# Expert outputs weighted on leaving PSUM and added to the result by accumulating indirect DMAs, in place of a table that is stored, loaded and summed

### What does this kernel compute?

```python
h = h + _L0_ffn_ref(_layernorm(h, axis=-1), ...)   # the MoE, added to its own input h
...
pos = (jnp.cumsum(one_hot, axis=0) - one_hot)[jnp.arange(N * K), flat_e].astype(jnp.int32)
keep = pos < cap
w_k = jnp.where(keep, flat_w, 0.0)
sum_w = jnp.zeros((N,), xf.dtype).at[tok].add(w_k)
w_norm = w_k / (sum_w[tok] + 1e-09)
slot = flat_e * cap + pos
slot_safe = jnp.where(keep, slot, E * cap)
expert_in = jnp.zeros((E * cap, d)).at[slot_safe].set(xf[tok], mode='drop').reshape(E, cap, d)
h = jax.nn.gelu(jnp.einsum('ecd,edf->ecf', expert_in, W1) + b1[:, None, :], approximate=False)
expert_out = (jnp.einsum('ecf,efd->ecd', h, W2) + b2[:, None, :]).reshape(E * cap, d)
contrib = expert_out[jnp.where(keep, slot, 0)]
y = jnp.zeros((N, d)).at[tok].add(contrib * w_norm[:, None])
```

### What was edited?

`x_rows` gets two more columns, the two weights of the token. VectorE reads them back with an expert's rows, selects the weight that belongs to this expert, and multiplies an expert's output by it after the bias add. The output is now one row-major tensor with 640 spare rows behind the tokens; `tok` is stored into it while the rows are being scattered, and GpSimd adds each expert's rows to it with indirect DMAs that accumulate. Empty slots, which were out of bounds before and skipped, now go to the spare rows. The zeroing of `y_tok`, its loads, the weighted sum and the final stores are gone.

```diff
-    FAR = 4 * T
+    XC = D + 4
...
-    x_rows = nc.dram_tensor("x_rows", [ROWS, D + 2], F32, kind="Internal").ap()
-    y_tok = nc.dram_tensor("y_tok", [TOPK * T, D], F32, kind="Internal").ap()
+    x_rows = nc.dram_tensor("x_rows", [ROWS, XC], F32, kind="Internal").ap()
...
-        is_second = sb("is_second", [P, ST])
+        spare = sb("spare", [P, ST])
...
+        share = [sb(f"share{i}", [P, ST]) for i in range(2)]
+        weight = [sb(f"weight{i}", [P, ST]) for i in range(2)]
...
-            sp.dma_start(y_tok.rearrange("(p n) d -> p (n d)", p=P), zero[:, 0:TOPK * T * D // P]).then_inc(zeroed, 16)
+            sp.dma_start(out[T:T + ST * P, :].rearrange("(t p) d -> p t d", p=P),
+                         zero[:, 0:ST * D].rearrange("p (t d) -> p t d", d=D)).then_inc(zeroed, 16)
...
+            for g in range(NG):
+                sp.wait_ge(tok_done, g + 1)
+                js = slice(TPG * g, TPG * (g + 1))
+                sp.dma_start(out_v[:, js, :], tok[:, js, :]).then_inc(out_stored, 16)
...
-            for g in (0, NG - 1, *range(1, NG - 1)):
-                js = slice(TPG * g, TPG * (g + 1))
-                for k in range(TOPK):
-                    sp.dma_start(picked[k][:, js, :], y_v[:, k, js, :]).then_inc(got[g], 16)
-            for g in range(NG):
-                if g < NG - 1:
-                    sp.wait_ge(out_ready, TPG * (g + 1))
-                else:
-                    sp.wait_ge(out_last, 1)
-                js = slice(TPG * g, TPG * (g + 1))
-                sp.dma_start(out[:, js, :], out_sb[:, js, :]).then_inc(out_stored, 16)
...
+            v.iota(spare[:, :], [[P, ST]], T + 1, 1, allow_small_or_imprecise_dtypes=True)
...
-            v.iota(z2[:, :, D], [[P, NT]], -FAR, 1, allow_small_or_imprecise_dtypes=True).then_inc(origin_ready, 1)
+            v.iota(z2[:, :, D], [[P, NT]], 1, 1, allow_small_or_imprecise_dtypes=True).then_inc(origin_ready, 1)
...
+            pool.wait_ge(out_stored, 16 * NG)
             for e in range(NE):
...
                         pool.wait_ge(out_copied, OUT_RING + 2 * e + (t > 0) + 1)
-                    v.indirect_dma_start(y_tok, bass.IndirectOffsetOnAxis(ap=dest_i[e % 2][:, t:t + 1], axis=0),
-                                         ob[e % 2][:, t, :], None, bounds_check=TOPK * T - 1, oob_is_err=False)\
-                        .then_inc(rows_out, 16)
-
-            js = slice(TPG * (NG - 1), NT)
-            pool.wait_ge(weighted, 1)
-            own.link(v.tensor_tensor(out_sb[:, js, :], tok[:, js, :], picked[0][:, js, :], ALU.add))
-            pool.wait_ge(weighted, 2)
-            v.tensor_tensor(out_sb[:, js, :], out_sb[:, js, :], picked[1][:, js, :], ALU.add).then_inc(out_last, 1)
+                    v.indirect_dma_start(out, bass.IndirectOffsetOnAxis(ap=dest_i[e % 2][:, t:t + 1], axis=0),
+                                         ob[e % 2][:, t, :], None, bounds_check=T + ST * P - 1,
+                                         compute_op=ALU.add).then_inc(rows_out, 16)
...
-
-            act.wait_ge(got[NG - 1], 16 * TOPK)
-            for k in range(TOPK):
-                for j in range(TPG * (NG - 1), NT):
-                    last = v.activation(picked[k][:, j, :], picked[k][:, j, :], ACT.Copy, scale=wk[:, k, j:j + 1])
-                last.then_inc(weighted, 1)
...
                 own.link(v.tensor_tensor(posk[:, :, js], posk[:, :, js], slotk[:, :, js], ALU.add))
-                v.tensor_copy(into[:, :, js], posk[:, :, js]).then_inc(idx_made, 1)
+                v.tensor_copy(into[:, :, js], posk[:, :, js])
                 own.link(v.tensor_tensor(wk[:, :, js], wk[:, :, js], keep[:, :, js], ALU.mult))
...
                 for k in range(TOPK):
-                    own.link(v.tensor_tensor(wk[:, k, js], wk[:, k, js], inverse, ALU.mult))
+                    last = v.tensor_tensor(z2[:, js, D + 2 + k], wk[:, k, js], inverse, ALU.mult)
+                last.then_inc(idx_made, 1)
...
                 dve.wait_ge(outputs_free, e + 1)
-                v.tensor_scalar(is_second[:, :], xb[i][:, :, D + 1], iota_e[:, bass.ds(e, 1)], float(T),
-                                ALU.not_equal, ALU.mult).then_inc(second_ready, 1)
-                dve.wait_ge(second_ready, e + 1)
-                v.scalar_tensor_tensor(dest[:, :], xb[i][:, :, D], float(FAR), is_second[:, :], ALU.add, ALU.add)\
-                    .then_inc(dest_sum, 1)
-                dve.wait_ge(dest_sum, e + 1)
-                v.tensor_copy(dest_i[i][:, :], dest[:, :]).then_inc(dest_ready, 1)
+                first = iota_e[:, bass.ds(e, 1)]
+                v.scalar_tensor_tensor(dest[:, :], xb[i][:, :, D], 0.0, spare[:, :], ALU.is_equal, ALU.mult)\
+                    .then_inc(spare_ready, 1)
+                v.scalar_tensor_tensor(share[0][:, :], xb[i][:, :, D + 1], first, xb[i][:, :, D + 2],
+                                       ALU.is_equal, ALU.mult)
+                v.scalar_tensor_tensor(share[1][:, :], xb[i][:, :, D + 1], first, xb[i][:, :, D + 3],
+                                       ALU.not_equal, ALU.mult).then_inc(shares_ready, 1)
+                dve.wait_ge(spare_ready, e + 1)
+                v.scalar_tensor_tensor(dest_i[i][:, :], xb[i][:, :, D], -1.0, dest[:, :], ALU.add, ALU.add)\
+                    .then_inc(dest_ready, 1)
+                dve.wait_ge(shares_ready, e + 1)
+                v.tensor_tensor(weight[i][:, :], share[0][:, :], share[1][:, :], ALU.add).then_inc(weight_ready, 1)
...
                                     b2_bc[:, bass.ds(e, 1), :].broadcast_to([P, t1 - t0, D]), ALU.add)\
+                        .then_inc(summed, 1)
+                    dve.wait_ge(summed, 2 * e + a + 1)
+                    if a == 0:
+                        dve.wait_ge(weight_ready, e + 1)
+                    v.tensor_tensor(ob[i][:, t0:t1, :], ob[i][:, t0:t1, :],
+                                    weight[i][:, t0:t1, None].broadcast_to([P, t1 - t0, D]), ALU.mult)\
                         .then_inc(out_copied, 1)
...
-
-            for g in range(NG - 1):
-                dve.wait_ge(got[g], 16 * TOPK)
-                for k in range(TOPK):
-                    for j in range(TPG * g, TPG * (g + 1)):
-                        ins = v.scalar_tensor_tensor(out_sb[:, j, :], picked[k][:, j, :], wk[:, k, j:j + 1],
-                                                     (tok if k == 0 else out_sb)[:, j, :], ALU.mult, ALU.add)
-                        if k == 0:
-                            own.mark(ins)
-                        else:
-                            ins.then_inc(out_ready, 1)
-                    own.need(own.count)
```

More of the change, by code:

```diff
@@ L141, in tower_kernel @@
         z = h_ring[:, 2:4, :].rearrange("p a b -> p (a b)").rearrange("p (j d) -> p j d", d=D)
-        out_sb = h_ring[:, 0:2, :].rearrange("p a b -> p (a b)").rearrange("p (j d) -> p j d", d=D)
         ps = ctx.enter_context(nc.psum_tensor("ps", [P, 8 * HALF], F32))
@@ L153, in tower_kernel @@
         xT = [big[:, 15, i * HALF:(i + 1) * HALF] for i in range(2)]
-        zero = big[:, 4:14, :].rearrange("p a b -> p (a b)")[:, 0:ROWS * (D + 2) // P]
+        zero = big[:, 4:14, :].rearrange("p a b -> p (a b)")[:, 0:ROWS * XC // P]
         flat = big[:, :, :].rearrange("p a b -> p (a b)")
-        z2 = flat[:, 0:NT * (D + 2)].rearrange("p (j c) -> p j c", c=D + 2)
+        z2 = flat[:, 0:NT * XC].rearrange("p (j c) -> p j c", c=XC)
         o0 = 3 * L
@@ L160, in tower_kernel @@
         w2b = [flat[:, o0 + (2 + i) * FF:o0 + (3 + i) * FF].rearrange("p (c d) -> p c d", d=D) for i in range(2)]
-        o1, XW = o0 + 4 * FF, ST * (D + 2)
-        xb = [flat[:, o1 + i * XW:o1 + (i + 1) * XW].rearrange("p (t c) -> p t c", c=D + 2) for i in range(2)]
+        o1, XW = o0 + 4 * FF, ST * XC
+        xb = [flat[:, o1 + i * XW:o1 + (i + 1) * XW].rearrange("p (t c) -> p t c", c=XC) for i in range(2)]
         o2 = o1 + 2 * XW
@@ L167, in tower_kernel @@
         hid = [flat[:, o3 + i * FC * CAP:o3 + (i + 1) * FC * CAP].rearrange("p (f c) -> p f c", f=FC) for i in range(2)]
-        picked = [a_ring[:, 2 * k:2 * k + 2, :].rearrange("p a b -> p (a b)").rearrange("p (j d) -> p j d", d=D)
-                  for k in range(TOPK)]
         lg = sb("lg", [P, NT, NE])
@@ L200, in tower_kernel @@
          z2T_ready, z2T_copied, logits_ready, shifted, exped, counted, pos_ready, idx_made, scattered,
-         xeT_ready, xeT_copied, hid_psum, hid_ready, out_psum, out_copied, second_ready, dest_sum, dest_ready, weighted, out_ready, out_last, out_stored,
+         xeT_ready, xeT_copied, hid_psum, hid_ready, out_psum, out_copied, spare_ready, shares_ready, dest_ready, weight_ready, summed, out_stored,
          chain_dve, chain_pool, chain_act) = [sem(name) for name in """
@@ L210, in tower_kernel @@
             z2T_ready z2T_copied logits_ready shifted exped counted pos_ready idx_made scattered
```

(10 more changed lines are left out.)

### Where does the old version spend its time?

The page is one execution under the profiler, slowest core; times in us unless marked ns, Lnnn a source line. Parts: engine busy times, 40 slices in busy tenths (PEclk is TensorE's granted clock), DMA queues, the critical chain, the costliest instruction groups (busy, mean ns, idle before and its releaser), DMA issues.

```text
span 543.8 us, 4401 instructions
## 1 busy us (share of the span) xinstructions
PE 343.8 (63%) x1152; PEld 180.4 (33%) x1152; DVE 414.4 (76%) x623; ACT 186.0 (34%) x240; POOL 328.8 (60%) x192
## 2 busy tenths in 40 slices
PE   0497546596396576677666675696740089999910
PEld 0254212242132222232222221343240068787710
DVE  5588499999999999999999999999878012222215
ACT  0044772225255126463243563212511022323301
POOL 6689038877469665488666688566376505535431
PEclk9999655887988898798789789797855579999975
DMA  4307394019420039300078200000211123434125
GB/s 120 65 0 328 99 380 167 0 40 345 162 77 0 1 104 366 132 22 0 1 245 301 77 1 0 0 1 1 92 54 39 40 58 91 130 100 125 33 79 158
DMA packets 37817, 54.81 MB, mean 101 GB/s; under 512 B 7282, under 2 KB 17067, under 8 KB 37542
## 3 DMA queue, kind: packets, MB, share of 16 engines
q1 hardware_dynamic: 34982, 50.03, 28.0%
q0 software_dynamic: 2816, 4.57, 3.0%
HBM read 45.00 MB, written 10.82 MB: 103 GB/s over the span
## 4 chain that ended last, share of the span: by engine, by line
DVE 39%; PE 22%; issue 21%; DMA 6%; POOL 5%; ACT 5%; SPq 1%; DVEq 1%; ACTq 0%; POOLq 0%; PEldq 0%
PE ps L1028 21%; DVE h_ring L946 19%; DVE h_ring L940 7%; DMA big<-in_W 2%; POOL g_ring L454 2%; POOL x_rows L471 2%; DVE du L924 2%; DVE rest L811 1%; ACT a_ring L632 1%; DVE tok L772 1%; DMA a_ring<-y_tok 1%; DVE h_ring L1015 1%; DVE ps L822 1%; POOL big L414 1%; DVE stats L755 1%
## 5 line engine op out<-in xcount | busy, mean ns | idle before, releaser
L454 POOL TENSOR_TENSOR g_ring<-h_ring,big 128x1024 f32<-128x1024 f32 x64 | 196.1, 3078 | 112.7 <-issue 63.1
L946 DVE TENSOR_TENSOR_SCAN h_ring<-a_ring,h_ring (+1 forms) x64 | 199.0, 3136 | 0.1
L1028 PE MATMUL ps<-g_ring,ident 128*128 128x512 f32 x256 | 151.8, 725 | 15.0 <-POOL g_ring L444 9.2
L1028 PE MATMUL ps<-split,sel 96*128 96x512 bf16 (+1 forms) x160 | 60.2, 450 | 85.9 <-DVE h_ring L940 82.8
L632 ACT ACTIVATE a_ring<-dt,negA 128x1024 f32<-128x1024 f32 (+1 forms) x64 | 71.5, 1143 | 124.2 <-DVE h_ring L946 93.7
L1028 PEld LDWEIGHTS ps<-g_ring,ident 128*128 128x128 f32 x256 | 59.6, 236 | 77.7 <-issue 62.4
L1028 PE MATMUL ps<-big 128*128 128x128 f32 (+1 forms) x448 | 75.5, 326 | 3.7 <-DMA big<-in_W 1.3
L940 DVE TENSOR_TENSOR h_ring<-du,ps 128x1024 f32 (+1 forms) x64 | 74.4, 1201 | 0.5 <-DVE du L924 0.5
L483 POOL DMA_INDIRECT y_tok<-big,dest_i x40 | 38.8, 971 | 53.5 <-DVE big L998 42.9
L1028 PEld LDWEIGHTS ps<-big 128*128 128x128 f32 x448 | 59.7, 194 | 16.8 <-issue 5.6
L1028 PEld LDWEIGHTS ps<-split,sel 96*128 96x128 bf16 x160 | 14.8, 109 | 144.1 <-DVE h_ring L940 100.2
(11 more groups left out here) (164 smaller groups left out, 336.7 us busy)
## 6 DMA issues: line engine op xcount, KB each, us to landing
big<-c_dram SPq DMA_DIRECT2D x64, 512.0 KB, 9.0
big<-in_W SPq DMA_DIRECT2D x16, 256.0 KB, 3.1
x_rows<-big SPq DMA_DIRECT2D x1, 2600.0 KB, 9.6
big<-x_rows SPq DMA_DIRECT2D x8, 325.0 KB, 3.2
y_tok<-big SPq DMA_DIRECT2D x1, 2048.0 KB, 14.0
a_ring<-y_tok SPq DMA_DIRECT2D x8, 256.0 KB, 5.1
out<-h_ring SPq DMA_DIRECT2D x4, 256.0 KB, 2.5
y_tok<-big,dest_i POOLq DMA_INDIRECT x40
```

The source lines that it names most:

```text
L454: v.tensor_tensor(g_ring[:, n % GU, :], h_ring[:, n % GU, :], big[:, n, :], ALU.mult)\
L946: v.tensor_tensor_scan(h_ring[:, i + r, :], a_ring[:, i + r, :], h_ring[:, i + r, :], 0.0, ALU.mult, ALU.add).then_inc(scanned, 1)
L1028: return v.matmul(out_ap, lhsT, rhs, start=start, stop=stop)
```

### What were the times without the change?

| | us |
|---|---|
| Median of 3 runs | 542.66 |
| Lowest and highest run | 542.2, 542.89 |
| Span of the profiled execution, first to last instruction | 543.8 |
| VectorE busy in the span | 414.4 (76%) |
| TensorE matmul busy | 343.8 (63%) |
| GpSimd busy | 328.8 (60%) |
| Indirect stores into `y_tok`, 40 of them, 971 ns each | 38.8 |

### What did the forecast say?

TensorE was taken to set the 9.7 us expert period, with a chain at the end: 543.8 - 18.6 + 1.2 + 0.6 + 1.0 = 528.0 us span, about 527 us timed; with a small overrun 528.5 us, range 524.5 to 541.

### What happened to the run time?

The kernel now needs 1.4% more time.

The changed kernel takes 550.31 us (median of 4 runs, 549.78 to 552.39) against 542.77 us (542.2 to 543.98): the ratio is 1.0143, with a 95% interval of 1.012 to 1.0166. The forecast was 528.5 us.

A forecast was written before the change was run, and what follows sets the result against it.

The forecast's parts named there:

- the price of the accumulate: At GpSimd's expert-row stores: the accumulating store must also read its destination; no row prices it, taken as 1 us over plain landing.
- a longer landing: After the last expert's store: the accumulating store's landing was taken as 1 us over the plain 2.08 us.
- the longer issue: On GpSimd: no term of its own in the sum; only the slower case had issue and landing together 4.4 us longer.
- the right bound: GpSimd's loop between experts: 8.1 us in TensorE's 9.7 us period; about 1.6 us more is free, anything beyond counts seven times more.
- the strongest way to the other side: Issue and landing take 4.4 us longer, the loop becomes 12.5 us, GpSimd paces experts: about 550 us timed; slower had chance 0.12.
- The table's load, its sum and the final stores: At the kernel's end, from 525.17 to 543.8 us: 18.6 us, all on the path and all removed.
- The scatter indices of the second router group: Before the scatters: indices released only after weights are normalised, six more VectorE operations at about 0.2 us, adding 1.2 us.
- The multiply: In the last expert: the multiply by the weight, priced like a half's 0.42 us bias add, delays final issues by about 0.6 us.

### Why was the prediction wrong?

The forecast was 528.5 us (range 524.5 to 541) and a faster kernel; measured were 550.31 us against 542.77 us.

**The main cause: an accumulating indirect store costs GpSimd 1.54 us to issue where a plain one costs 0.97 us.** With it, GpSimd's loop for one expert is longer than TensorE's work on one, and GpSimd paces the experts. The changed kernel with plain stores in place of accumulating ones took 534.5 us, and the kernel before with nothing changed but that its stores accumulate took 559.6 us, both beside 544.49 us for the kernel before. TensorE was hardly delayed by the change (its closing drain ends at 519.9 us, 519.2 us before): the loss is the backlog of GpSimd's stores behind it. Why the issue takes longer, no run shows.

**The step that failed** is the price of the accumulate. The prediction's sum took 1 us for a longer landing and put the longer issue at nothing, since no row priced it. The landing was about right, at 1.2 us; the issue was not. The prediction had the right bound beside it: GpSimd's loop for one expert, 8.1 us (5.2 us from the first issue to the last, 2.08 us to land, 0.84 us to restart), had 1.6 us of room in TensorE's 9.7 us, and all beyond counts seven times more. The loop became, in the mean of seven steps, 7.5 + 3.3 + 0.9 us, 11.78 us before rounding: 2.3 us more from the first issue to the last, 1.2 us more from the last issue's start to its landing. So the issue alone used up the room. The mean step went from 9.75 to 11.78 us, 14.3 us over seven steps, and the last expert's stores took 2.6 us longer. The mechanism was named, as the strongest way to the other side, with a loop of 12.5 us and about 550 us, and a slower kernel was given a chance of 0.12. That those 550 us came out is luck: the loop was 0.7 us shorter, 5 us over seven steps, and a cost that nobody had counted put 5 us back.

**That second cost is GpSimd's closing drain**, the instruction that ends its program. The prediction let the kernel end when the last rows land. The last rows landed at 543.6 us and the span ended at 548.7 us, because GpSimd's drain ends 6.6 us after its last instruction. Before, that drain ran beside the end of the weighted sum and the result's stores, and ended with the kernel, 7.3 us after GpSimd's last addition and 18.4 us after the last expert rows had landed. So of the 18.6 us behind the last landing, 5.1 us came back. With GpSimd's work ended one expert early, and the last expert's rows stored by SyncE, the kernel took 540.09 us and still ended 5 us after its last landing. This cost alone did not turn the sign: with plain stores the drain was exposed for 6 us and the kernel was faster than before by 1.9%.

**What held.** The table's load, its sum and the final stores are gone, 18.6 us, as forecast. The scatter indices of the second router group wait 1.16 us longer, for the weights (408.83 to 409.99 us), forecast as 1.2 us. The multiply takes 0.42 and 0.56 us for the two halves; it was forecast to delay the last expert by 0.6 us, and is hidden there, since GpSimd is the slower engine. The rows written for empty slots are not the cause: with them skipped, the issue stayed at 1.54 us and the time at 549.5 us (against the kernel before on the same chip half a per cent less than the full change). They lengthen the landing, from 2.7 to 3.2 us; accumulating by itself took it from 2.08 to 2.7 us, in the kernel before with accumulating stores.

**Why the wait matters as much as the issue.** Five issues of 1.84 us, gaps included, are 9.2 us and would fit in TensorE's time. With odd experts sent to a second tensor, so that no expert waits for the one before, the step was 9.99 us and the time 540.17 us (before: 544.49 us) at the same issue cost. With one target the wait is needed: the Trainium skill ("DMA: Bandwidth & Descriptors", section "Rules for kernel authors") says that an accumulate reads its destination and writes it later, so that another write in between is lost, and that the earlier DMA's semaphore is to be waited for. No run here shows such a loss. The wait was there before too, and was hidden while a loop took 8.1 us.

### What carries over to other kernels?

When work is moved into a DMA's own arithmetic, price the instruction on the engine that issues it, not only the transfer, and put the whole loop of that engine (issues, landing, restart) beside the pace of the engine that it follows: a loop with 1.6 us of room in 9.7 us could not take 3.7 us more. And when the last stage of a kernel is removed, look at what ran beside it: an engine that closes slowly, as GpSimd did by some 7 us, comes into view as soon as its own work is the last.

### What was not expected of the hardware?

An accumulating indirect store of 128 rows of 512 bytes takes GpSimd 1.54 us, a plain one 0.97 us, with all of its rows in bounds as with a third of them out of bounds; in the DMA queue it shows as 144 packets against 32. GpSimd's closing drain ended 6.5 to 7.3 us after its last instruction in all seven kernels profiled, whether that was an addition (6.6 and 7.3 us), a plain store (7.3 us) or an accumulating one (6.5 to 6.7 us). A wait that the profile puts down to TensorE's queue can be GpSimd's: look at which drain ends last.
